# Two decoder layers on eight cores: the residual stream passes through TensorE, norms read PSUM, linear values go by pairs of chunks

## The chip, the cores and the metric

The kernel runs on one Trainium2 chip, on all eight of its cores, with one launch. The time is the device time in microseconds of the slowest core. The profile is one execution of the program, read on its slowest core (core 2 of 0 to 7). Every core holds one of the two batch rows whole: four cores compute the same row from beginning to end, and each of them writes a quarter of its 512 tokens.

## The reference

The input x is 2 x 512 tokens of 128 features, with a context of 77 tokens for each row. Six sublayers follow, each of them added to the stream after a layer norm of it:

```
x = x + L0_attn(norm(x))            # 16 heads of 8, 4 key heads, RMS norm and rotary, window of 32 keys, softmax, pair mix, Wo
x = x + L0_xattn(norm(x), ctx)      # softmax over 77 context tokens, Wo, bo
x = x + L0_ffn(norm(x))             # 128 -> 512, gelu, -> 128, b2
x = x + L1_attn(norm(x))            # silu(q), silu(k), rotary, causal LINEAR attention, gate, a norm of its own, Wo
x = x + L1_xattn(norm(x), ctx)      # as the first, with biases and a padding mask
x = x + L1_ffn(norm(x))             # base product + ONE of 8 adapters, chosen by the loss of 8 small autoencoders
```

The last sublayer encodes all 512 tokens of a row with eight experts, forms for each the mean squared error of its reconstruction, takes the expert with the least, and adds that expert's adapter. The losses need every token of the row, the output only the core's own quarter.

## The kernel before

The 512 tokens are two halves of 256 (b = 0, 1), each two chunks of 128. The halves have their own tiles and their own four of the eight PSUM banks, bank[b][0..3], of 512 columns each. While one half waits for a norm or an exponential, TensorE works for the other. All data are fp32, so each product and each transpose shows in the trace as two records, with two weight loads; zero products and masks are bf16.

There is no planner at run time: for each engine a list of calls is written out by hand, which is the order of its queue, and each call waits on counted semaphores. An engine never passes a waiting instruction. So what matters beside the durations is where a call stands in its engine's list.

The stream X[b] lies in SBUF. After each sublayer the output product writes two blocks of bank[b][1] (`output`, line 1283), VectorE adds them to X (`add_to_x`, line 784, once for both chunks), and then takes the norm: statistics of each chunk (`norm_stats`, line 770), mean and variance (`norm_moments`, 775), ScalarE's logarithm and exponential for the inverse root (459, 464), the normalisation of each chunk (`normalise`, 779), TensorE's transpose (`transpose_xn`, 1274), ScalarE's copy to xnT (474), and the next projection (1280). GpSimd adds the output biases to X after the normalisation (`add_bias`, 357), as the next addition demands. The one norm that reads PSUM is the inner norm of the linear attention, LN_GATE.

The linear attention works by chunks of 64 tokens, eight in a row (four in a half). Per chunk there are outer products of keys and values (`linear_states`, 1577), masked by head on VectorE (952) and summed from chunk to chunk by GpSimd (`sum_states`, 383); products of keys and queries (`linear_products`, 1591), masked by causality on VectorE (`causal`, 959, eight of 0.68 us); and the values (`linear_values`, 1608 the state's part, 1612 sixteen small products, one per head). Chunks of even number use rows 0 to 63 of the array, odd ones 64 to 127.

Zero products (`keep_warm`, 1262) multiply a zero tile into a bank that nobody reads; they do no work that the result needs. Fourteen stand at the start, before and while x arrives, and 26 in the lists later, fourteen of these among the linear values.

The encoders of the last sublayer take one bank for both chunks: a product with a row of ones lays the bias (`encoder_bias`, 1644), the encoder product adds to it (1649), and ScalarE applies relu for each chunk (589) once both are there. Then the gram products of hidden values and x (`gram`, 1660) sum over all tokens; the losses, the choice and the adapter follow.

## Time and profile before

| | |
|---|---|
| Median of 3 runs | 139.01 us (139.01 to 149.97) |
| The profiled execution | 138.74 us |
| Its span on core 2 | 137.0 us (the eight cores: 136.2 to 137.0) |
| Mean granted TensorE clock | 0.990 to 0.997 of 2.4 GHz |
| Busy: TensorE, VectorE, ScalarE, GpSimd | 122.5, 74.6, 67.0, 19.9 us |
| The chain that ended last, by engine | TensorE 70%, ScalarE 12%, VectorE 9%, DMA 4% |

The span runs from the first to the last instruction of the core; the run's own time is 1.74 us longer. The chain is followed back from the last instruction to what released each, so its shares say what the time is made of, while busy time says how much each engine did. All weights and inputs, 5.0 MB, are loaded in the first 22 us, and nothing moves later but the output.

### The profile page before, as it was taken

How to read it: one execution, taken by the hardware profiler on the slowest of the kernel's cores; microseconds unless marked ns; L12 is line 12 of the kernel's file. 1: busy time of each engine (PE TensorE's matmuls, PEld its weight loads, DVE VectorE, ACT ScalarE, POOL GpSimd, SP SyncE). 2: the span in 40 equal slices, each digit the busy share in tenths (PEclk: the TensorE clock that was granted, in tenths of full speed). 3: DMA queues.
4: the chain of work that ended last, by engine and by line, in shares of the span. 5: the costliest groups of instructions: out<-in, count | busy, mean ns of one | idle time of the engine just before them, and what ended most of it. 6: DMA issues, size and time to landing. Idle time of an engine off the chain costs nothing.

```text
span 137.0 us, 3491 instructions; the slowest of 8 cores (136.2 to 137.0 us)
## 1 busy us (share of the span) xinstructions
PE 122.5 (89%) x1424; PEld 78.2 (57%) x1424; DVE 74.6 (54%) x224; ACT 67.0 (49%) x149; POOL 19.9 (14%) x55
## 2 busy tenths in 40 slices
PE   5979998987897899999989996999689999989973
PEld 2357675955544345358777863686344646536752
DVE  0618979097585263415546978524849650453371
ACT  3226339369414515699768793002351348445330
POOL 8000000201001300200200065000022000038600
PEclk9999999999999999999999999999999999999997
DMA  2899960000000000000000000000000000000000
GB/s 65 176 291 331 370 227 10 5 0 5 2 0 5 0 0 0 5 0 0 0 0 0 5 0 7 0 5 5 0 0 0 5 0 0 5 2 0 0 0 19
DMA packets 2481, 5.29 MB, mean 39 GB/s; under 512 B 649, under 2 KB 1442, under 8 KB 2338
## 3 DMA queue, kind: packets, MB, share of 16 engines
q1 hardware_dynamic: 2466, 5.07, 12.0%
q8 instruction: 11, 0.18, 0.5%
q14 instruction: 4, 0.03, 0.1%
HBM read 5.01 MB, written 0.07 MB: 37 GB/s over the span
## 4 chain that ended last, share of the span: by engine, by line
PE 70%; ACT 12%; DVE 9%; DMA 4%; issue 2%; SPq 1%; DVEq 0%
PE banks L1280 9%; PE banks L1520 5%; PE banks L1456 5%; DMA pack_a<-in_pack_a 4%; PE banks L1510 4%; PE banks L1274 4%; PE banks L1612 3%; PE banks L1262 3%; PE banks L1348 3%; PE banks L1660 3%; PE banks L1477 3%; PE banks L1283 2%; ACT win_probs L502 2%; ACT win_exp L497 2%; PE banks L1372 2%
## 5 line engine op out<-in xcount | busy, mean ns | idle before, releaser
L907 DVE TENSOR_REDUCE shift<-banks 128x8 f32<-128x616 f32 x16 | 12.3, 795 | 7.7 <-PE banks L1456 7.7
L357 POOL TENSOR_TENSOR X<-X,rows 128x256 f32<-128x256 f32 x8 | 5.8, 726 | 73.3 <-DVE xn L779 56.0
L1262 PE MATMUL banks<-zeros 128*128 128x512 bf16 x40 | 13.0, 440 | 1.5 <-POOL zeros L323 1.5
L459 ACT ACTIVATE lnv<-mv,eps 128x2 f32<-128x2 f32 x14 | 4.1, 295 | 18.4 <-DVE mv L775 18.3
L1456 PE MATMUL banks<-k_heads,qx 32*128 32x308 f32 x64 | 9.3, 442 | 0.1
L779 DVE TENSOR_SCALAR xn<-X,mv,rstd 128x128 f32<-128x128 f32 x20 | 6.1, 341 | 5.4 <-ACT rstd L464 5.4
L770 DVE BATCH_NORM_STATS2 stats<-X 128x6 f32<-128x128 f32 x24 | 5.9, 283 | 4.6 <-DMA X<-in_x 4.3
L1274 PE MATMUL banks<-ident_sb,xn 128*128 128x128 f32 x24 | 6.4, 315 | 2.2 <-DVE xn L779 2.2
L1520 PE MATMUL banks<-probs,pack_b 128*32 128x256 f32 (+1 forms) x96 | 8.1, 387 | 0.3 <-ACT probs L526 0.3
L784 DVE TENSOR_TENSOR X<-X,banks 128x256 f32<-128x256 f32 x10 | 4.2, 419 | 7.4 <-PE banks L1283 6.0
L1262 PEld LDWEIGHTS banks<-zeros 128*128 128x128 bf16 x40 | 4.0, 113 | 6.8 <-issue 3.6
L841 DVE TENSOR_REDUCE shift_b<-banks 128x8 bf16<-128x512 f32 x8 | 5.2, 683 | 4.0 <-PE banks L1348 4.0
L919 DVE TENSOR_TENSOR oT<-banks,den_rT 128x256 f32<-128x256 f32 x4 | 1.7, 424 | 10.4 <-ACT den_rT L541 6.0
L1510 PE MATMUL banks<-probs,vx 128*32 128x256 f32 (+1 forms) x96 | 7.3, 382 | 0.0
L497 ACT ACTIVATE win_exp<-banks 128x512 f32<-128x512 f32 x8 | 4.5, 599 | 4.4 <-PE banks L1356 4.4
L1274 PEld LDWEIGHTS banks<-ident_sb,xn 128*128 128x128 f32 x24 | 3.1, 139 | 6.0 <-DVE xn L779 3.8
L474 ACT ACTIVATE xnT_row<-banks 128x256 f32<-128x256 f32 x10 | 3.8, 384 | 5.1 <-PE banks L1274 5.0
L1612 PE MATMUL banks<-win_probs,win_exp 64*32 64x64 f32 x256 | 5.2, 219 | 1.2 <-DVE win_probs L959 1.2
L526 ACT ACTIVATE probs<-banks,mask_col 128x512 f32<-128x512 f32 x8 | 4.8, 688 | 2.7 <-PE banks L1477 2.7
L446 ACT ACT_TABLE_LOAD x4 | 5.1, 1283 | 0.9 <-PEq L2039 0.8
L1456 PEld LDWEIGHTS banks<-k_heads,qx 32*128 32x128 f32 x64 | 4.3, 185 | 1.9 <-issue 1.1
L959 DVE TENSOR_TENSOR win_probs<-banks,pack_d 128x512 f32<-128x512 f32 x8 | 4.9, 679 | 0.5 <-PE banks L1591 0.5
(213 smaller groups left out, 267.8 us busy)
## 6 DMA issues: line engine op xcount, KB each, us to landing
pack_e<-in_pack_e SPq DMA_DIRECT2D x1, 1038.5 KB, 11.8
pack_b<-in_pack_b SPq DMA_DIRECT2D x1, 835.5 KB, 10.4
pack_a<-in_pack_a SPq DMA_DIRECT2D x1, 709.5 KB, 8.4
pack_c<-in_pack_c SPq DMA_DIRECT2D x1, 514.0 KB, 9.4
pack_d<-in_pack_d SPq DMA_DIRECT2D x1, 481.0 KB, 10.1
pack_a<-in_pack_a SPq DMA_DIRECT2D x1, 336.0 KB, 6.2
pack_m<-in_pack_m SPq DMA_DIRECT2D x1, 320.0 KB, 8.7
X<-in_x SPq DMA_DIRECT2D x2, 128.0 KB, 3.2
```

Source lines behind the costliest of these rows:

```text
L357: pool.tensor_tensor(X[b][:, :, :], X[b][:, :, :], rows[:, i, :].unsqueeze(1).broadcast_to([P, NC, P]), ALU.add).then_inc(biased[b], 1)
L497: act.activation(win_exp[b][:, g, :], bank[b][g][:, :], ACT.Exp, scale=SCALE).then_inc(exp_done[b], 1)
L770: dve.bn_stats(stats[b][:, c, :], norm_source(b, ln)[:, c, :]).then_inc(stats_done[b], 1)
L779: dve.tensor_scalar(norm_target(b, ln, c), norm_source(b, ln)[:, c, :], mv[b][:, c, 0:1], rstd[b][:, c:c + 1], ALU.subtract, ALU.mult).the ...
L907: dve.tensor_reduce(shift[b][:, c, 2 * i:2 * i + 2, 0:GH], banks[b][:, 2 * i:2 * i + 2, 0:GK].rearrange("p g (h k) -> p g h k", k=S2), AX. ...
L1262: pe.matmul(target[:, :], zeros[:, 0:P], zeros[:, :], start=True, stop=True)
L1274: mm = pe.transpose(bank[b][0][:, tok(c)], norm_target(b, ln, c), ident)
L1280: return pe.matmul(target, weights, xnT[b][:, NOW], start=True, stop=True)
L1456: mm = pe.matmul(bank[b][g][:, 0:GK], qx[b][group, tok(c)], k_heads[l][group, :, :].rearrange("p h s -> p (h s)"), start=(l == 0), stop=Tr ...
L1510: mm = pe.matmul(bank[b][1][WIN * g:WIN * (g + 1), 0:T], vx[l][rows_r, r, g, :], probs_of(b, l, r, g), start=(r == 0), stop=(r == NR - 1))
L1520: mm = pe.matmul(bank[b][0][WIN * g:WIN * (g + 1), 0:T], w("b", "same_head")[rows_r, WIN * n:WIN * (n + 1)], probs_of(b, l, r, g), start=( ...
L1612: mm = pe.matmul(dst[WIN * g:WIN * (g + 1), :], v_heads[b][r, n // 2, h, :], causal_p[b][r, n // 2, CH * h:CH * (h + 1)], start=(before[0] ...
```

## The change

Seven things change together.

- The residual is added on TensorE. Before each output product a product of the identity with X[b][:, c] opens the block (`residual`), and the output adds to it. The two chunks of a half now lie at the head of two banks (`OUT_BANK`), not in two blocks of one. There are five sublayers with this and four blocks in each: twenty identity products.
- The norms read the stream from PSUM, each chunk's statistics as soon as that chunk's output is there. X is written back to SBUF afterwards by `keep_stream`, which adds the output bias on the way (for the norm ahead of the linear attention it only copies). `add_to_x`, `add_cross`, `add_ffn` and GpSimd's `add_bias` are gone; products that reuse those banks wait for the copy.
- `linear_values` takes a pair of chunks: the state products of both, and then the sixteen heads with the even and the odd chunk in turn. `linear_states` likewise takes even and odd chunks in turn.
- The encoders of the two chunks get a bank each, with a bias product of 256 columns for each, and relu starts when its own chunk is there.
- Layer 1's context keys, values and the expert products move to other banks, for room.
- The order of calls is another on all engines.
- Zero products behind the start are 19 and not 26. They stand three at the start of the attention, one in layer 0, three and three and one in the linear attention, one, two, one and one in the second cross attention, two and one at the encoders.

The core of the diff:

```diff
-        KV_BANKS = ((bank[1][2], bank[1][3]), (bank[0][2], bank[0][3]))
+        KV_BANKS = ((bank[1][2], bank[1][3]), (bank[0][3], bank[0][3][:, S2 + NR:512]))
...
-        ADDED = {LN_ATT0: 0, LN_X0: 1, LN_F0: 2, LN_ATT1: 3, LN_X1: 4, LN_F1: 5}
+        ADDED = {LN_X0: 1, LN_F0: 2, LN_ATT1: 3, LN_X1: 4, LN_F1: 5}
+        OUT_BANK = {LN_X0: 1, LN_F0: 2, LN_ATT1: 1, LN_X1: 2, LN_F1: 2}
+        ROW_OF = {LN_X0: 0, LN_F0: 1, LN_X1: 2, LN_F1: 3}
...
-            def add_bias(b, i, ln):
...
-                pool.tensor_tensor(X[b][:, :, :], X[b][:, :, :],
-                                   rows[:, i, :].unsqueeze(1).broadcast_to([P, NC, P]),
-                                   ALU.add).then_inc(biased[b], 1)
...
+            def stream(b, ln):
+
+                return banks[b][:, OUT_BANK[ln]:OUT_BANK[ln] + NC, 0:P]
+
             def norm_source(b, ln):
-                return by_block(bank[b][1]) if ln == LN_GATE else X[b]
+                if ln == LN_ATT0:
+                    return X[b]
+                return by_block(bank[b][1]) if ln == LN_GATE else stream(b, ln)
...
-                    dve.wait_ge(x_new[b], ADDED[ln])
+                    dve.wait_ge(out_ps[b], NC * (ADDED[ln] - 1) + c + 1)
...
-            def add_to_x(b, i, count):
-                dve.wait_ge(out_ps[b], count)
-                dve.tensor_tensor(X[b][:, :, :], X[b][:, :, :], by_block(bank[b][i]), ALU.add).then_inc(x_new[b], 1)
+            def keep_stream(b, ln):
+
+                dve.wait_ge(out_ps[b], NC * ADDED[ln])
+                if ln == LN_ATT1:
+                    dve.tensor_copy(X[b][:, :, :], stream(b, ln)).then_inc(x_new[b], 1)
+                else:
+                    if ln == LN_X0:
+                        dve.wait_ge(rows_in, 16)
+                    elif ln == LN_X1:
+                        dve.wait_ge(bv_added, 1)
+                    dve.tensor_tensor(X[b][:, :, :], stream(b, ln),
+                                      rows[:, ROW_OF[ln], :].unsqueeze(1).broadcast_to([P, NC, P]), ALU.add
+                                      ).then_inc(x_new[b], 1)
...
-            def output(b, c, weights):
-                mm = pe.matmul(bank[b][1][:, tok(c)], oT[b][:, tok(c)], weights, start=True, stop=True)
-                if c == NC - 1:
-                    mm.then_inc(out_ps[b], 1)
+            def out_block(b, ln, c):
+
+                return bank[b][OUT_BANK[ln] + c][:, 0:P]
+
+            def residual(b, ln, c):
+
+                if ln == LN_X0:
+                    if c == 0:
+                        pe.wait_ge(pv_copied[b], 2)
+                    else:
+                        pe.wait_ge(o_done[b], 2)
+                elif ln == LN_F0:
+                    pe.wait_ge(xexp_done[b], NPROB)
+                elif ln == LN_ATT1:
+                    pe.wait_ge(gelu_done[b], c + 1)
+                elif ln == LN_X1:
+                    pe.wait_ge(lin_dve[b], GATED_DVE)
+                else:
+                    pe.wait_ge(xexp_done[b], 2 * NPROB)
+                if ADDED[ln] > 1:
+                    pe.wait_ge(x_new[b], ADDED[ln] - 1)
+                pe.matmul(out_block(b, ln, c), ident, X[b][:, c, :], start=True, stop=False, skip_group_check=True)
+
+            def output(b, ln, c, weights):
+                pe.matmul(out_block(b, ln, c), oT[b][:, tok(c)], weights, start=False, stop=True, skip_group_check=True
+                          ).then_inc(out_ps[b], 1)
...
+            def linear_values(b, m):
+
+                if m == 0:
...
+                dst = [bank[b][2 + odd][:, q_block(m, CH)] for odd in range(2)]
+                for odd in range(2):
+                    from_b, from_n = before_chunk(b, 2 * m + odd)
...
                 for i in range(4):
                     for g in range(4):
                         h = 4 * g + i
-                        mm = pe.matmul(dst[WIN * g:WIN * (g + 1), :], v_heads[b][r, n // 2, h, :],
...
+                        for odd in range(2):
+                            r = slice(CH * odd, CH * odd + CH)
+                            mm = pe.matmul(dst[odd][WIN * g:WIN * (g + 1), :], v_heads[b][r, m, h, :],
...
-            def encoder_bias(b):
+            def encoder_bias(b, c):
...
-                pe.matmul(bank[b][1][:, :], ones[0:1, :], b_enc[0:1, :].unsqueeze(1).broadcast_to([1, NC, NE * EH]),
+                pe.matmul(bank[b][1 + 2 * c][:, 0:NE * EH], ones[0:1, :], b_enc[0:1, :],
```

How the lists move is told by three places. In the names, xn is the normalised stream before its transpose, ident_sb the identity, and a row with x2 or more stands for so many instructions in a row.

TensorE, the linear values of both halves: 1608 and 1634 are the states' part, 1612 and 1641 the heads, 1262 and 1255 the zero products, 1621 and 1651 the transposes of the gated output. Before, the first five of the eight calls:

```order
L1612 MATMUL banks<-win_probs,win_exp 32x64 x16
L1262 MATMUL banks<-zeros 128x512 x6
L1608 MATMUL banks<-qT,state 128x64
L1612 MATMUL banks<-win_probs,win_exp 32x64 x16
L1608 MATMUL banks<-qT,state 128x64
L1612 MATMUL banks<-win_probs,win_exp 32x64 x16
L1262 MATMUL banks<-zeros 128x512 x3
L1608 MATMUL banks<-qT,state 128x64
L1612 MATMUL banks<-win_probs,win_exp 32x64 x16
L1262 MATMUL banks<-zeros 128x512 x2
L1608 MATMUL banks<-qT,state 128x64
L1612 MATMUL banks<-win_probs,win_exp 32x64 x16
```

After the change, all of them:

```order
L1634 MATMUL banks<-qT,state 128x64
L1641 MATMUL banks<-win_probs,win_exp 32x64 x32
L1255 MATMUL banks<-zeros 128x512 x3
L1634 MATMUL banks<-qT,state 128x64 x2
L1641 MATMUL banks<-win_probs,win_exp 32x64 x32
L1634 MATMUL banks<-qT,state 128x64 x2
L1641 MATMUL banks<-win_probs,win_exp 32x64 x32
L1651 MATMUL banks<-ident_sb,xn 128x128 x2
L1634 MATMUL banks<-qT,state 128x64 x2
L1641 MATMUL banks<-win_probs,win_exp 32x64 x32
L1255 MATMUL banks<-zeros 128x512
```

Eight calls of sixteen head products became four of thirty-two, the state products stand in twos, and of the fourteen zero products among them (eleven are in the rows of before, three stand farther on) three are left; a fourth comes behind the last.

VectorE, the end of the linear attention and the norm of layer 1's cross attention: 784 is the addition to X, 783 the copy of the stream, 770 and 761 the statistics, 775 and 766 the moments, 779 and 770 the normalisation, 907 and 908 the maxima of the scores. Before:

```order
L770 BN_STATS stats<-banks 128x6 x2
L784 TENSOR_TENSOR X<-X,banks 128x256
L775 BN_AGGR mv<-stats 128x2 x2
L770 BN_STATS stats<-X 128x6 x2
L775 BN_AGGR mv<-stats 128x2 x2
L779 TENSOR_SCALAR xn<-banks,mv,rstd 128x128 x2
L779 TENSOR_SCALAR xn<-X,mv,rstd 128x128 x2
L784 TENSOR_TENSOR X<-X,banks 128x256
L770 BN_STATS stats<-X 128x6 x2
L775 BN_AGGR mv<-stats 128x2 x2
L907 TENSOR_REDUCE shift<-banks 128x2x4
L779 TENSOR_SCALAR xn<-X,mv,rstd 128x128 x2
```

After the change:

```order
L761 BN_STATS stats<-banks 128x6 x2
L766 BN_AGGR mv<-stats 128x2 x2
L761 BN_STATS stats<-banks 128x6 x2
L766 BN_AGGR mv<-stats 128x2 x2
L770 TENSOR_SCALAR xn<-banks,mv,rstd 128x128 x4
L783 TENSOR_TENSOR X<-banks,rows 128x256
L761 BN_STATS stats<-banks 128x6 x2
L783 TENSOR_TENSOR X<-banks,rows 128x256
L766 BN_AGGR mv<-stats 128x2 x2
L770 TENSOR_SCALAR xn<-banks,mv,rstd 128x128 x2
L908 TENSOR_REDUCE shift<-banks 128x2x4 x4
```

The statistics of half 1 no longer have an addition ahead of them; the copy stands behind them, ahead of the moments, and the first maximum has gone behind both normalisations.

TensorE, the second half's scores in layer 0's cross attention: 1456 and 1478 are the scores for the maxima, 1463 and 1485 the transposes of the maxima, 1473, 1477, 1495 and 1499 the scores, 1488, 1492, 1510 and 1514 the scores of the left keys, 1510 and 1532 the values, 1520 and 1542 the sums. Before (here 1510 is the values):

```order
L1456 MATMUL banks<-k_heads,qx 128x308 x4
L1488 MATMUL banks<-shiftT,less_head 128x256 x2
L1492 MATMUL banks<-qx,k_heads 52x256 x4
L1456 MATMUL banks<-k_heads,qx 128x308 x2
L1520 MATMUL banks<-probs,pack_b 32x256 x4
L1456 MATMUL banks<-k_heads,qx 128x308 x2
L1520 MATMUL banks<-probs,pack_b 32x256 x4
L1510 MATMUL banks<-probs,vx 32x256 x4
L1463 MATMUL banks<-ident_sb,shift 128x128 x2
L1520 MATMUL banks<-probs,pack_b 32x256 x4
L1510 MATMUL banks<-probs,vx 32x256 x4
L1473 MATMUL banks<-shiftT,less_head 128x256 x4
```

After the change (here 1510 is the left scores):

```order
L1478 MATMUL banks<-k_heads,qx 128x308 x4
L1542 MATMUL banks<-probs,pack_b 32x256 x4
L1532 MATMUL banks<-probs,vx 32x256 x4
L1478 MATMUL banks<-k_heads,qx 128x308 x4
L1510 MATMUL banks<-shiftT,less_head 128x256 x2
L1514 MATMUL banks<-qx,k_heads 52x256 x4
L1485 MATMUL banks<-ident_sb,shift 128x128 x2
L1542 MATMUL banks<-probs,pack_b 32x256 x4
L1495 MATMUL banks<-shiftT,less_head 128x256 x4
L1499 MATMUL banks<-qx,k_heads 128x256 x4
L1495 MATMUL banks<-shiftT,less_head 128x256 x4
L1499 MATMUL banks<-qx,k_heads 128x256 x4
```

Between the pairs of maxima scores stand now one run of sums and one of values, where the left scores and two runs of sums separated them; between the transposes and the scores at the end one run is left of two.

## Rows read from the trace of the kernel before

**Rows 1.** The page, parts 1 and 2: busy us; granted clock in forty slices.
```profile
PE 122.5 (89%) x1424; PEld 78.2 (57%) x1424; DVE 74.6 (54%) x224; ACT 67.0 (49%) x149; POOL 19.9 (14%) x55
PEclk9999999999999999999999999999999999999997
```

**Rows 2.** Groups by form: busy us, mean ns of one | idle before, releaser.
```profile
L784 DVE TENSOR_TENSOR X<-X,banks 128x256 f32<-128x256 f32 x10 | 4.2, 419 | 7.4 <-PE banks L1283 6.0 <-PE banks L1536 1.4
L357 POOL TENSOR_TENSOR X<-X,rows 128x256 f32<-128x256 f32 x8 | 5.8, 726 | 73.3 <-DVE xn L779 56.0 <-DVE hx L779 17.3
L770 DVE BATCH_NORM_STATS2 stats<-X 128x6 f32<-128x128 f32 x24 | 5.9, 283 | 4.6 <-DMA X<-in_x 4.3
L770 DVE BATCH_NORM_STATS2 stats<-banks 128x6 f32<-128x128 f32 x4 | 1.0, 289 | 1.6 <-PE banks L1621 1.6
L779 DVE TENSOR_SCALAR xn<-X,mv,rstd 128x128 f32<-128x128 f32 x20 | 6.1, 341 | 5.4 <-ACT rstd L464 5.4
L779 DVE TENSOR_SCALAR xn<-banks,mv,rstd 128x128 f32<-128x128 f32 x4 | 1.5, 405 | 0.6 <-ACT rstd L464 0.6
L526 ACT ACTIVATE probs<-banks 128x512 f32<-128x512 f32 x8 | 4.4, 601 | 1.2 <-PE banks L1477 1.2
L1644 PE MATMUL banks<-b_enc,ones 1*128 1x512 f32 x4 | 2.2, 640 | 0.0
L1372 PE MATMUL banks<-win_probs,v_win 64*32 64x128 f32 x128 | 2.5, 274 | 0.4 <-ACT win_probs L502 0.4
```

**Rows 3.** Timeline of VectorE, 36 to 52 us: start us, us, what.
```profile
40.29 0.80 DVE L907 TENSOR_REDUCE shift<-banks 128x8 f32<-128x616 f32 x1 [0.44 <-PE banks L1456]
...
47.13 1.50 DVE L907 TENSOR_REDUCE shift<-banks 128x8 f32<-128x616 f32 x2 [3.32 <-PE banks L1456]
...
50.20 0.80 DVE L907 TENSOR_REDUCE shift<-banks 128x8 f32<-128x616 f32 x1 [0.50 <-PE banks L1456]
```

**Rows 4.** Chain of waits, whole span: start us, us, what.
```profile
50.15 0.57 PE banks L1520 x8
50.72 0.43 PE banks L1510 x8
...
52.52 0.32 PE banks L1473 x4
...
62.08 0.44 PE banks L1283 x4
...
101.19 0.48 ACT qx L520
...
118.11 0.64 PE banks L1283 x4
```

**Rows 5.** Timeline of ScalarE: start us, us, what.
```profile
60.73 1.86 ACT L545 ACTIVATE oT_raw<-banks,pack_c 128x256 f32<-128x256 f32 x4
```

**Rows 6.** Chain of waits, 84 to 96 us: shares of the stretch, then pieces.
```profile
by line: PE banks L1612 39.7%; PE banks L1262 29.6%; PE banks L1608 11.4%; DVE win_probs L959 10.1%; PE banks L1621 5.8%; DVE xn L969 2.9%; issue 2.6%; DVEq L968 0.2%
...
85.15 0.65 PE banks L1612 x32
85.80 1.40 PE banks L1262 x6
...
87.37 0.58 PE banks L1612 x32
87.95 0.36 PE banks L1608 x2
...
94.58 0.62 PE banks L1612 x32
```

**Rows 7.** Waits: engine line waited for: us, times, longest.
```profile
PEld banks L1280 <- issue: 3.2, 7, 1.0
```

**Rows 8.** Timeline of TensorE at the start.
```profile
1.49 5.14 PE L1262 MATMUL banks<-zeros 128*128 128x512 bf16 x14 [1.49 <-POOL zeros L323]
...
1.89 0.15 PEld L1262 LDWEIGHTS banks<-zeros 128*128 128x128 bf16 x1 [0.28 <-issue]
```

407 lines of the change are left out of this document (208 added, 199 removed).

## The prediction

> **What bounds the kernel now.** I read the page first. TensorE holds nine tenths of the span, the other engines about half of it or less, and the granted clock is at its full 2.4 GHz but for the last slice [rows 1]. A busy TensorE is not one at its peak, so this says where the chain runs, not that the chain is arithmetic. The chain of waits says what the time is: pieces of TensorE work, and between two sublayers a norm that runs through VectorE, ScalarE, VectorE and TensorE again. In the groups by form the reader is to see two things. Each sublayer ends in an addition X<-X,banks of 419 ns on which the norm's statistics wait, ten of them [rows 2]; and GpSimd waited 73.3 us for its eight bias additions, which therefore block nothing and are worth nothing by themselves [rows 2]. In the stretch of the linear values the chain is TensorE alone, and 29.6% of twelve microseconds there are zero products [rows 6].
>
> All sums are made against the profiled execution: 138.74 us with a span of 137.0, so 1.74 lie around the span and are kept. The median of the runs is 139.01, 0.27 more.
>
> **The change, in the order of time.** I follow the new order of calls with the durations of the old rows and say at each stage how much earlier its end comes than before.
>
> *Prices first.* A residual product is one fp32 product of 128x128; two such products take 0.44 us [rows 4], so 0.22 each and 4.4 for twenty. Against it stand 26 zero products that become 19, at 1.40 / 6 = 0.23 each [rows 6], and an encoder bias whose 512 columns were made for each half in two records of 640 ns, and whose halves are now made apart, as many columns in all [rows 2]: nothing. VectorE loses ten additions and gains ten copies of the same form, off the chain. A normalisation that reads PSUM takes 405 ns instead of 341, a statistic 289 instead of 283 [rows 2]: two of each on a chain make 0.14 longer, against 0.42 saved, 0.28 net per norm, a little more where the first chunk's statistic starts before the second chunk's product ends. The Trainium skill (Perfetto Trace Analysis, Optimizing Scalar/DVE Operations) puts a VectorE instruction's overhead at about 60 ns on SBUF and 125 on PSUM, which would give each statistic 65 ns more too. By that, an estimate, a norm would save 0.12 less; the row of the statistics, 6 ns, decides for me.
>
> *Up to 27 us: nothing.* The window scores of half 0 start some 0.6 us sooner, since the mean squares of half 1 stand behind them, but ScalarE's logarithm and root of half 1 now fall among the window exponentials and take it back. Three more zero products lie where TensorE waits for the first weights. Bounds: 0.3 either way.
>
> *27 to 52.5 us: 2.5 earlier.* The fourth maximum of half 0 waited 0.44 us for its scores [rows 3], because an output transpose and a zero product stood ahead of them; now they stand ahead of it. The norm of half 1 saves 0.28 more, and its copy passes ahead of one exponential of 601 ns [rows 2], of which I count 0.38. That is 1.1. Then the four maxima of half 1: they ran from 47.13 to 51.00 for 4 x 0.80 of work (less, as two in a row take 1.50) [rows 3]; the left scores and a run of sums now stand behind the pairs and not between, and some 0.8 of the waits go. Of the sums and values that TensorE did between the last maximum and the scores at 52.52 (0.57 + 0.43 twice [rows 4]), all but one run of 0.57 is pushed behind or was done before: 0.6 more with the queue.
>
> *52.5 to 60.7: 1.3 lost again.* What was pushed behind, and four residual products (0.88), now stand ahead of the first half's output, and the sums' logarithm and inverse of half 1 ahead of the copy that the table load follows. The first gelu, at 60.73 before [rows 5], comes 1.2 earlier. This is where the gain of the stage before meets TensorE's whole load.
>
> *60.7 to 85.15: 0.7 more, 1.9 in all.* The stage alternates between table loads and norms; the two norms ahead of the linear attention save 0.28 each and overlap, and interleaved chunk states and one query rotation moved behind them give the rest.
>
> *85.15 to 95.2, the linear values: 3.0 more, 4.9 in all.* The chain runs from 85.15 to 94.58 + 0.62 = 95.20, 10.05 us, all TensorE [rows 6]. Of the twelve microseconds 29.6%, 3.55, are the fourteen zero products. Three remain inside: 0.7. That is 2.85 gone; the state products, which stood one before each chunk, now stand two before a pair, and give 0.1. I take the pair at twice one chunk: 32 records in 0.58 are 18 ns each [rows 6]. The nearest row for products that use both halves of the rows is the window values, which stream twice the columns [rows 2] and run at the same pace in the chain, so neither row says that alternating the halves makes it faster. Bounds: 0, and half of eight times 0.58, 2.3 faster. VectorE has the causal products of half 1 done 2.4 us after those of half 0, and the first two pairs and zeros take longer, so nothing new waits there; that is the cover, and if it goes the run ends no sooner than VectorE.
>
> *95.2 to 101.2: 0.6 more, 5.5 in all.* Here the addition lay openly on the chain, and both halves' statistics queue behind it; two norms at 0.28. The first cross query of layer 1, at 101.19 [rows 4], comes 5.5 earlier.
>
> *101.2 to the end: nothing more.* Two further zero products and four residual products (1.3) against the additions ahead of the last norms (0.6) and an encoder that no longer waits for both chunks. At the output of half 0, 118.11 [rows 4], still 5.5. In the last norm ScalarE now does the logarithm and root of half 1 ahead of the copy of half 0, which delays the encoders of half 0 by about what the others gain. The last gram products end 5.5 earlier, and the tail is the same.
>
> *An allowance.* My working lets every product follow its forerunner at once. TensorE's weight loads waited for issue alone seven times for 3.2 us at the projections [rows 7], 0.46 each. Twenty new products break runs at new places; I take two such waits, 0.9. So 138.74 - (2.5 - 1.3 + 0.7 + 3.0 + 0.6) + 0.9 = 134.1.
>
> **Rivals.**
>
> *The residual products lie on the chain.* TensorE works in order, and an output can't follow before its residual, which waits for the stream to be copied. For it: nine tenths busy, and the stage from 52.5 where I find it myself. Against it: most stand where TensorE waits for a norm anyway. I have counted 2.2 of their 4.4 us as on the path; were the rest on it too, and a copy of 0.42 waited for twice, the time is 134.1 + 2.2 + 0.84 = 137.1: no change that can be told.
>
> *The pairs run faster than two chunks.* Half of what the bound allows, 1.2, and no issue waits: 132.0.
>
> *The clock falls, and the kernel is slower than before.* Place: the linear values and the norm after them. TensorE waits over a microsecond there for the causal products, and eleven of fourteen zero products go. What the lower level costs stands at the start: a weight load came each 0.15 + 0.28 = 0.43 us for a zero product, the pace of 1.2 GHz (the granted clock reads full there, but ten at this pace and four at the other make up the 5.14), against 0.23 later [rows 6, 8]. The Trainium skill (TensorE: Matmul & The Clock Gate, Why this matters for your kernels) says that gaps between bursts throw the clock back; the trace shows no such fall outside the ends [rows 1]. If all of the linear run, 7.1 us, and half of the 6.0 from 95.20 to the query at 101.19 were TensorE at half pace, the time would be 134.1 + 7.1 + 3.0 = 144.2. It ends slower by over 2% only if more than 7.7 of those 10.1 are lost, so three quarters of the stretch must fall. For it speaks that fourteen fillers were there; against it that the run gets denser in real products, and that residual products fill gaps of the norms.
>
> **How the numbers follow.** This kernel's measurement tells about 2% from no change, 2.8 us: faster is below 136.2, slower above 141.8. My forecast's own case, 132.5 to 136.2: 0.67. Faster pairs or no allowance, 130.5 to 132.5: 0.13. Residuals on the chain, or an order that gains less than my working, 136.2 to 141.8: 0.13. The clock: 0.07, nearly all slower. The predicted time is 134.1. The range, from 131.4 (allowance unneeded and 1.8 of the pairs' bound) to 137.3 (the first rival), leaves out about 0.06 below and 0.12 above. Faster 0.80, same 0.13, slower 0.07.
>
> **What would show it.** In the new trace: zero products 33 with the fourteen of the start; statistics with no addition ahead; the linear values' run near 7.1 us and starting near 83.3, which is the largest term; the scores of half 1 in layer 0 near 50, the first gelu near 59.5; the query of layer 1 near 95.7 and the output of half 0 near 112.6. Wrong would be a granted clock under 0.97 on most cores, a linear run above 8.5, weight loads that wait for the copy X<-banks, or a second half in layer 0 whose gain is gone by the first gelu.

## The result

The changed kernel takes 135.49 us (median of 4 runs, 135.47 to 135.51), the kernel before 139.07 beside it: a ratio of 0.974 [0.972, 0.976], **faster by 3.6 us**. Forecast were 134.1, a range of 131.4 to 137.3, and faster with 0.80. Side and range held; the gain was 3.6 and not 4.9, and it did not come together from the parts that I had named. Executions over 1.5% above the fastest of their kernel, or with a whole die at a lower granted clock, as the 149.97 us of the kernel before, are left out of every ratio.

The page of after (of core 2, one of the three cores at 133.3 us), its busy time, TensorE and granted clock by slices, and the groups that answer to [rows 1, 2]:

```profile
span 133.3 us, 3556 instructions; the slowest of 8 cores (131.6 to 133.3 us)
...
PE 120.0 (90%) x1452; PEld 82.9 (62%) x1461; DVE 75.8 (57%) x224; ACT 65.7 (49%) x149; POOL 14.1 (11%) x47
...
PE   5989999999788699999999998798789999999973
...
PEclk9999999999999999999999999999999999999995
...
L761 DVE BATCH_NORM_STATS2 stats<-banks 128x6 f32<-128x128 f32 x24 | 6.4, 297 | 8.5 <-PE banks L1299 5.1
L770 DVE TENSOR_SCALAR xn<-banks,mv,rstd 128x128 f32<-128x128 f32 x20 | 7.2, 405 | 3.9 <-ACT rstd L449 3.8
...
L1296 PE MATMUL banks<-X,ident_sb 128*128 128x128 f32 x40 | 7.3, 283 | 0.0
```

TensorE is as busy a share as before, the chain is as much TensorE's (70%), and the clock is full but for the end. Seven zero products and ten additions have gone; forty records of the residual are new (two to a product). The statistics wait for the output product (L1299) itself.

Where the time went, by the same marks in both profiled executions (138.74 and 135.51 us; core 2 before, core 3 after). "Earlier" is summed from the start.

| mark | before | after | earlier | this stage | forecast |
|---|---|---|---|---|---|
| first window maximum, half 1 | 27.14 | 27.66 | -0.5 | -0.5 | 0 |
| cross scores, half 1, layer 0 | 52.45 | 51.09 | 1.4 | +1.9 | +2.5 |
| first gelu | 60.73 | 60.57 | 0.2 | -1.2 | -1.3 |
| first linear value | 85.15 | 84.56 | 0.6 | +0.4 | +0.7 |
| last linear value ends | 95.16 | 90.64 | 4.5 | +3.9 | +3.0 |
| first cross query, layer 1 | 101.19 | 97.04 | 4.2 | -0.4 | +0.6 |
| output of half 0, layer 1 | 118.04 | 113.72 | 4.3 | +0.2 | 0 |
| the choice of experts | 132.76 | 128.96 | 3.8 | -0.5 | 0 |
| the span ends | 137.0 | 133.3 | 3.7 | -0.1 | 0 |
| the run's own time | 138.74 | 135.51 | 3.2 | -0.5 | 0 |

The forecast also kept 0.9 back for waits for issue at the new products. They are there, from the waits of core 3:

```profile
PEld banks L1296 <- issue: 1.1, 3, 0.4
```

But all such waits of the weight loads together are no longer than before, 17.6 us against 18.6, so nothing was added by them, and the sum came near for another reason: the stages that came out worse than forecast took what was kept back.

**The start.** Timeline of TensorE and ScalarE, core 3 (start, length, instruction, count, idle time before and what ended it):

```profile
7.59 0.39 PE L1267 MATMUL banks<-ident_sb,xn 128*128 128x128 f32 x2
7.81 0.81 PE L1255 MATMUL banks<-zeros 128*128 128x512 bf16 x3
8.01 0.38 ACT L459 ACTIVATE xnT_row<-banks 128x256 f32<-128x256 f32 x1 [1.69 <-PE banks L1267]
8.29 0.20 ACT L449 ACTIVATE rstd<-lnv 128x2 f32<-128x2 f32 x1
9.01 0.56 PE L1267 MATMUL banks<-ident_sb,xn 128*128 128x128 f32 x2 [0.39 <-DVE xn L770]
9.40 0.88 PE L1273 MATMUL banks<-xnT_row,pack_a 128*128 128x256 f32 x3
```

The inverse root of half 1 (8.29) stands behind the copy of half 0 on ScalarE, the transposes of half 1 (9.01) wait for it, and the first projection (9.40) stands behind them on TensorE. It began at 8.00 before. On every core of after it begins 1.8 us behind the first transpose. The three zero products are not the cause. They lie in TensorE's wait, and in the kernel without them (below, "No zero products behind the start") the same 1.8 us pass. Core 3 of that kernel:

```profile
7.42 0.38 PE L1267 MATMUL banks<-ident_sb,xn 128*128 128x128 f32 x2
8.12 0.20 ACT L449 ACTIVATE rstd<-lnv 128x2 f32<-128x2 f32 x1
8.84 0.56 PE L1267 MATMUL banks<-ident_sb,xn 128*128 128x128 f32 x2 [1.04 <-DVE xn L770]
9.23 0.44 PE L1273 MATMUL banks<-xnT_row,pack_a 128*128 128x256 f32 x1
```

The order is not the whole delay either. The first transpose stands behind the fourteen zero products of the start, and these ended at 6.3 us on core 0 of after and at 7.75 on core 3, since on core 3 all of them came at 0.43 us each and on core 0 only the first half did. On core 0 the projection began at 7.98.

**The linear values.** Weight loads of TensorE, core 3: L1634 the states of a pair, L1641 its 64 head records.

```profile
86.16 0.63 PEld L1634 LDWEIGHTS banks<-qT,state 128*128 128x128 f32 x4
86.86 0.70 PEld L1641 LDWEIGHTS banks<-win_probs,win_exp 64*32 64x32 f32 x64
87.65 0.52 PEld L1634 LDWEIGHTS banks<-qT,state 128*128 128x128 f32 x4
88.23 0.70 PEld L1641 LDWEIGHTS banks<-win_probs,win_exp 64*32 64x32 f32 x64
89.02 0.20 PEld L1651 LDWEIGHTS banks<-ident_sb,xn 128*128 128x128 f32 x2
```

From 88.23 to 89.02 are 0.79 us for 64 records, 12.3 ns each; before, 0.58 for 32 are 18 [rows 6]. The run takes 6.1 us and not the 7.1 of the forecast.

**Behind them** the norm's chain lies open. VectorE and TensorE, core 3:

```profile
90.88 0.73 DVE L770 TENSOR_SCALAR xn<-banks,mv,rstd 128x128 f32<-128x128 f32 x2 [0.60 <-ACT rstd L449]
91.34 0.33 PE L1267 MATMUL banks<-ident_sb,xn 128*128 128x128 f32 x1 [0.38 <-DVE xn L770]
91.51 0.40 PE L1296 MATMUL banks<-X,ident_sb 128*128 128x128 f32 x2
91.74 0.27 PE L1267 MATMUL banks<-ident_sb,xn 128*128 128x128 f32 x1
```

Before, this transpose stood straight behind the last linear value (95.09). Now TensorE waits for it (0.38 us). A residual also stands between the two transposes; that this costs nothing is shown below.

### The profile page after: what moved, and what is told of

The parts are those of the page before. It is cut to its first block, busy times and chain, and to the rows that moved or that the text cites. A ratio compares the mean times of both kernels' runs of the same rounds, so it can differ in the third digit from the quotient of the medians.

```text
span 133.3 us, 3556 instructions; the slowest of 8 cores (131.6 to 133.3 us)
## 1 busy us (share of the span) xinstructions
PE 120.0 (90%) x1452; PEld 82.9 (62%) x1461; DVE 75.8 (57%) x224; ACT 65.7 (49%) x149; POOL 14.1 (11%) x47
## 4 chain that ended last, share of the span: by engine, by line
PE 70%; ACT 15%; DVE 11%; issue 2%; POOL 1%; DVEq 0%; POOLq 0%
PE banks L1273 8%; PE banks L1255 6%; PE banks L1478 4%; PE banks L1532 4%; PE banks L1542 4%; PE banks L1267 4%; PE banks L1368 3%; PE banks L1696 3%; PE banks L1499 3%; ACT win_probs L487 3%; PE banks L1299 2%; PE banks L1296 2%; PE banks L1560 2%; ACT win_exp L482 2%; DVE win_probs L952 2%
## 5 line engine op out<-in xcount | busy, mean ns | idle before, releaser
L1255 PE MATMUL banks<-zeros 128*128 128x512 bf16 x26 | 9.7, 507 | 2.0 <-POOL zeros L325 1.6
L761 DVE BATCH_NORM_STATS2 stats<-banks 128x6 f32<-128x128 f32 x24 | 6.4, 297 | 8.5 <-PE banks L1299 5.1
L770 DVE TENSOR_SCALAR xn<-banks,mv,rstd 128x128 f32<-128x128 f32 x20 | 7.2, 405 | 3.9 <-ACT rstd L449 3.8
L1478 PE MATMUL banks<-k_heads,qx 32*128 32x308 f32 x64 | 8.6, 441 | 0.6 <-ACT qx L505 0.6
L376 POOL TENSOR_TENSOR state<-state 128x128 f32<-128x128 f32 x6 | 2.8, 474 | 44.8 <-DVE state L945 44.5
L920 DVE TENSOR_TENSOR oT<-banks,den_rT 128x256 f32<-128x256 f32 x4 | 1.7, 424 | 10.2 <-ACT den_rT L526 9.3
L1296 PE MATMUL banks<-X,ident_sb 128*128 128x128 f32 x40 | 7.3, 283 | 0.0
L1542 PE MATMUL banks<-probs,pack_b 128*32 128x256 f32 (+1 forms) x96 | 6.9, 383 | 0.0
L1296 PEld LDWEIGHTS banks<-X,ident_sb 128*128 128x128 f32 x40 | 5.9, 194 | 1.2 <-issue 1.1
L511 ACT ACTIVATE probs<-banks 128x512 f32<-128x512 f32 x8 | 4.5, 602 | 2.6 <-PE banks L1499 2.6
```

Of the source, the lines that this page charges most:

```text
L511: act.activation(probs[b][:, NG * r + 2 * k:NG * r + 2 * k + 2, :], banks[b][:, 2 * k:2 * k + 2, T * r:T * (r + 1)], ACT.Exp, bias=mask_co ...
L761: dve.bn_stats(stats[b][:, c, :], norm_source(b, ln)[:, c, :]).then_inc(stats_done[b], 1)
L770: dve.tensor_scalar(norm_target(b, ln, c), norm_source(b, ln)[:, c, :], mv[b][:, c, 0:1], rstd[b][:, c:c + 1], ALU.subtract, ALU.mult).the ...
L1255: pe.matmul(target[:, :], zeros[:, 0:P], zeros[:, :], start=True, stop=True)
L1296: pe.matmul(out_block(b, ln, c), ident, X[b][:, c, :], start=True, stop=False, skip_group_check=True)
L1478: mm = pe.matmul(bank[b][g][:, 0:GK], qx[b][group, tok(c)], k_heads[l][group, :, :].rearrange("p h s -> p (h s)"), start=(l == 0), stop=Tr ...
```

## The experiments

Ratios are to the kernel before, run on the same chip. The time is that of the slowest core, and cores differ by up to 1.7 us in the profiled run of after, so I read stages inside a core. They repeat well: from the first linear value to ScalarE's first cross query, 16.03 or 16.04 us on all eight cores of before, and 12.48 on core 3 of after.

### The start undone

```diff
-            keep_warm(bank[1][0], 3)      # after the first transposes
-            shift_room(1)                 # GpSimd, ahead of zero_operand()
             zero_operand()
+            shift_room(1)
...
-            copy_xnT(0, LN_ATT0)          # ScalarE
             ln_root(1, LN_ATT0)
+            copy_xnT(0, LN_ATT0)
```

> The changed kernel with its start undone in three places: no three zero products after the first transposes, GpSimd clears the zero operand first, ScalarE takes the root of half 1 ahead of the copy of half 0. Theory A (the late start stands on the chain to the end): the first projection, at 9.4 to 9.6 us in the changed kernel's profile, comes back to 8.0 or earlier, the first maximum of half 1 to 27.2 or earlier, and the time falls by 0.5 to 1.0 us, to 134.5 to 135.0. Rival B (the delay is absorbed by ScalarE and VectorE before 27 us, and the first maximum of half 1 is late for another reason, the new order of the window products): the projection comes back, the maximum stays at 27.6, the time at 135.5.

134.71 us, 0.967 [0.963, 0.972]. Theory A holds: every core's first projection comes at 7.3 to 7.9 (8.0 to 9.4 in after), the first maximum of half 1 at 26.07 to 26.47 (26.2 to 27.7). The three edits were not run apart. The zero products can be ruled out, as shown above; that it is ScalarE's order is read from the chain of waits, and GpSimd's order moves the first zero product from 1.64 us to 1.39. **This version beats both kernels**, by 0.8 us against the changed one.

Then something else sets the pace. VectorE's first operation on the rotation tables, and the first maximum, core 2 of this kernel:

```profile
9.70 0.29 DVE L794 TENSOR_SCALAR mix_blocks<-pack_a 128x128 f32<-128x128 f32 x1 [2.66 <-DMA pack_a<-in_pack_a]
26.07 1.29 DVE L842 TENSOR_REDUCE shift_b<-banks 128x8 bf16<-128x512 f32 x2 [1.19 <-PE banks L1368]
```

and core 3 of the kernel called "the ends" below, on another chip:

```profile
11.11 0.29 DVE L794 TENSOR_SCALAR mix_blocks<-pack_a 128x128 f32<-128x128 f32 x1 [3.57 <-DMA pack_a<-in_pack_a]
27.48 1.29 DVE L842 TENSOR_REDUCE shift_b<-banks 128x8 bf16<-128x512 f32 x2 [1.24 <-PE banks L1368]
```

Both differ by 16.37 us, and so do the other cores of the two profiles but one (16.52, where VectorE waited for the last transfer, as told under "The tail"). In after the maximum comes 18.25 behind the first projection (cores 0 to 3: 7.98 to 26.23, 9.05 to 27.30, 9.24 to 27.49, 9.40 to 27.66), in before 19.1 (8.00 to 27.14, 7.19 to 26.29). So the new order gains 0.9 here, the late projection costs 1.4, and that is the -0.5 of the table. Where the projection is in time the tables' transfer decides.

### Pairs alone, zero products alone

Two kernels made from before. One has `linear_values` by pairs, with all fourteen zero products at 9, 2 and 3:

```diff
-            linear_values(0, 0) ... linear_values(1, 3)   # eight chunks
+            linear_values(0, 0)                           # four pairs, as in the change
+            keep_warm(bank[0][0], 9)
...
```

> The kernel before with the linear values by pairs of chunks alone: all fourteen zero products of that stretch stay, at 9, 2 and 3 between the pairs. Theory A (a product whose forerunner used the other half of the rows follows in 12.3 ns and not in 18): the run of the linear values, 10.05 us, becomes 8.5 to 8.9, and the time falls by 1.0 to 1.5 us to 137.6 to 138.1. Rival B (12.3 ns is not from the alternation): run 10.0, time 139.0. Rival C (the pairs are faster, but the norm of half 0 behind them is then what is waited for): run 8.5, the cross query of layer 1 hardly sooner, time 138.5 or more.

The other has before's chunks and three zero products instead of fourteen, between the second and the third:

```diff
-            keep_warm(bank[0][0], 6)
             linear_values(0, 1)
+            keep_warm(bank[0][0], 3)
             linear_values(0, 2)
-            keep_warm(bank[0][0], 3)
...
```

> The kernel before with three zero products instead of fourteen in the linear values, nothing else. Theory A (eleven at 0.23 us all lie on the chain, no other engine is waited for): 2.5 us less, 136.5. Rival B (the norm of half 0, gated values, transposes, statistics, is uncovered): the run of the linear values is 2.5 shorter, the cross query of layer 1 comes only 1.5 to 2.0 sooner, time 137.1 to 137.6. Rival C (the clock falls for want of fillers): granted clock under 0.97 in the records there and time 139 or more.

Nearly every run of either had single cores at a lower clock (137.86 us is the one run without, of the pairs; 137.15 of the zeros), so no ratio is given. In cores at full clock:

| from the first linear value | last one ends | first cross query |
|---|---|---|
| before | 10.01 | 16.04 |
| pairs alone | 8.36 | 14.71 |
| eleven zero products fewer | 8.00 | 14.02 |
| both and the rest (after) | 6.1 | 12.48 |

Pairs are worth 1.33, of 1.65 in the run itself: part of rival C. Eleven zero products are worth 2.02, less than the 2.5 of 0.23 each, and nothing of it is given back. Together 3.35 of the 3.56 us of this stage. The whole change gained 3.6 us, so the residual on TensorE, the norms from PSUM and the new order come to little in sum. No run has the residual products or the norms from PSUM by themselves, so what they are worth is not measured; the runs below price parts of them.

And **the clock rival is real in that kernel**. TensorE of core 3, then core 0, without the eleven (stretch, its length, busy time, records, granted clock, share of the DMA engines, GB/s):

```profile
83.00:86.00 3.00, 1.79 (x82) 1.00 0.02 5
86.00:89.00 3.00, 3.00 (x54) 0.58 0.00 0
89.00:92.00 3.00, 3.00 (x68) 0.50 0.02 5
95.00:98.00 3.00, 3.00 (x54) 0.50 0.02 5
98.00:101.00 3.00, 2.58 (x10) 0.64 0.00 0
```

```profile
83.00:86.00 3.00, 1.79 (x82) 1.00 0.02 5
86.00:89.00 3.00, 3.00 (x92) 1.00 0.03 5
```

The same work at the same time: one core falls to the lower level (1.2 GHz) behind the wait for the causal products and stays there for 13.7 us, the other does not. The fallen core's span is 139.7 against 134.6. The kernel's time is the slowest of eight cores, so this costs the whole gain. The pairs alone show falls too, at 27 to 34 us in one core and at 121 to 128 in two, and in six of seven runs. These are places where its instructions are those of the kernel before, of which only two in the 54 runs beside the experiments show a single core at such a clock (0.962). Why the pairs bring falls there stays open; fillers among the linear values can't be the only thing that decides. The changed kernel has as few fillers there and did not fall in its four runs: its clock was 0.984 or more on every core.

### The order within a pair

```diff
-                for i in range(4):
-                    for g in range(4):
-                        h = 4 * g + i
-                        for odd in range(2):
+                for odd in range(2):
+                    for i in range(4):
+                        for g in range(4):
+                            h = 4 * g + i
```

> The changed kernel with the sixteen products of the even chunk before the sixteen of the odd one in each pair, everything else as it is. Theory A (alternating the row halves is what makes 12.3 ns per record of 18): each pair takes 1.15 us instead of 0.79, the run of the linear values 7.4 instead of 6.0, and the time rises by 1.0 to 1.5 us to 136.5 to 137.0. Rival B (the pace comes from something else, as the state products ahead of both or the absence of zero products): no change, 135.5. Rival C (the pace is from alternation but the norm of half 0 is what ends last): pairs slower by 0.37 each, the time up by 0.5 at most.

0.976 [0.970, 0.982], which doesn't tell it from the change. The stage takes 12.89 and not 12.48. Weight loads of core 0:

```profile
87.64 0.52 PEld L1634 LDWEIGHTS banks<-qT,state 128*128 128x128 f32 x4
88.23 0.83 PEld L1641 LDWEIGHTS banks<-win_probs,win_exp 64*32 64x32 f32 x64
89.16 0.20 PEld L1651 LDWEIGHTS banks<-ident_sb,xn 128*128 128x128 f32 x2
```

and of the kernel with eleven zero products fewer, two chunks one by one:

```profile
87.59 0.30 PEld L1608 LDWEIGHTS banks<-qT,state 128*128 128x128 f32 x2
87.95 0.49 PEld L1612 LDWEIGHTS banks<-win_probs,win_exp 64*32 64x32 f32 x32
88.53 0.30 PEld L1608 LDWEIGHTS banks<-qT,state 128*128 128x128 f32 x2
88.90 0.49 PEld L1612 LDWEIGHTS banks<-win_probs,win_exp 64*32 64x32 f32 x32
89.48 0.20 PEld L1621 LDWEIGHTS banks<-ident_sb,xn 128*128 128x128 f32 x2
```

Two chunks one by one are 1.89 us (87.59 to 89.48), a pair with its halves one after the other 1.52, a pair that alternates 1.37. So my theory A was mostly wrong: alternating gives 0.15 of the 0.52, and 0.37 go with the two changes fewer between the state products and the small head products (0.59 against 0.73 us for the state products, 0.93 against 1.16 for the head products).

### Residual products twice

```diff
+                pe.matmul(out_block(b, ln, c), ident, X[b][:, c, :], start=True, stop=False, skip_group_check=True)
                 pe.matmul(out_block(b, ln, c), ident, X[b][:, c, :], start=True, stop=False, skip_group_check=True)
```

> The changed kernel with each of its twenty residual products issued twice (the second overwrites the first): 20 x 0.22 = 4.4 us more of TensorE work, at the places where the residuals stand. Theory A (the residual products lie on the chain, as where one stands ahead of an output whose operand is ready): 139.9. Theory B (the prediction's count, half of them on the chain): 2.2 more, 137.7, and most of it between the scores of half 1 in layer 0 and the first gelu, and after the first output of layer 1. Theory C (they fill waits): under 136.3. The checkpoints by stage say where.

138.53 us, 0.995 [0.993, 0.997]: 3.0 more than the change, of 4.4, between theories A and B. By stage against after (core 0): to the scores 0.5, to the gelu 0.5, to the first linear value 0.6, to the query 0.7, the rest to the choice 0.8. The 0.7 is 0.4 to 0.8 by core, as some cores wait for instructions within the linear values. The prediction's 2.2 was too little, and it had none of it in the first, the third and the fourth of these. Strictly this is the price of twenty more; the first twenty may have filled more waits.

### Both statistics late

```diff
-                    dve.wait_ge(out_ps[b], NC * (ADDED[ln] - 1) + c + 1)
+                    dve.wait_ge(out_ps[b], NC * ADDED[ln])
```

> The changed kernel, but both chunks' norm statistics wait for the second chunk's output product, as they did for the addition before. Theory A (the early statistic is part of the gain): the two output products end about 0.25 us apart and a statistic takes 0.29, so each norm ends 0.2 later, and with some eight norms on the chain the time rises by 1.0 to 1.6, to 136.5 to 137.1. Rival B (the second chunk bounds the norm anyway, or VectorE is not free when the first is ready): 135.5 to 135.8.

137.98 us, 0.987 [0.981, 0.993], 1.7 above the change by the ratios, with single cores at a lower clock in three of its four runs (in the profiled one core 4, at 98 us). So I go by a core at full clock. On core 1 it is 0.34, 0.20, 0.95, 0.21 and 0.14 for the same stages, 1.8 in all: more than theory A, and half of it in the stage between gelu and linear values. The prediction called this "a little more"; it is half as much as the whole gain.

### No zero products behind the start

```diff
-            keep_warm(...)      # all nineteen behind start_warm()
```

> The changed kernel without its nineteen zero products after the fourteen of the start. Theory A (the clock holds, since the changed kernel's products are denser than before's): those that stood on the chain go, three after the first transposes (0.8 to 1.3 us), four in the linear values (0.9), three ahead of the encoders (0.7), and the time falls by 2.0 to 2.7, to 132.8 to 133.5. Theory B (the clock falls, as in the kernel before with eleven fewer zero products, where two of eight cores ran at 0.50 from 87 to 99 us): single cores with a granted clock of 0.96 or less, and the slowest core, which is the time, at 137 or more. Where it falls tells which fillers are needed.

138.97 us, 0.995 [0.991, 1.000]. Theory B. The cores' spans and clocks, in one run:

```profile
core 0: 136.8 us, clock 0.933
core 1: 131.4 us, clock 0.999
core 2: 134.0 us, clock 0.970
...
core 5: 130.9 us, clock 1.000
```

TensorE on core 2, by stretches:

```profile
92.00:96.00 4.00, 2.92 (x15) 1.00 0.00 0
96.00:100.00 4.00, 3.07 (x26) 0.83 0.00 0
100.00:104.00 4.00, 3.86 (x28) 0.50 0.01 4
104.00:108.00 4.00, 3.34 (x44) 0.82 0.00 0
```

On core 5, which never fell, the kernel from the first maximum to the choice takes 100.2 us against 101.3 in after: sixteen zero products lie on the chain for 1.1 (the three of the start stand ahead of this stretch and cost nothing). Five of the other cores fell between 96 and 108 us, where three products stood among the first maxima of layer 1, and core 0 at 84 to 95 and again from 101. From the maximum to the choice the fallen cores take some 1.5 to 5.7 us longer than core 5, and the slowest core sets the time. So the nineteen cost about 1.1 and are worth some 3 in the time (a ratio of 0.995 against 0.974).

### The tail

```diff
             own_base()
+            keep_warm(bank[0][1], 3)
             own_up()
```

with the start undone.

> The changed kernel with its start undone (as in e1_start) and three zero products of 0.23 us in the tail, between the base product and the last products, where TensorE waits 0.90 us for the chosen experts. Theory A (in the cores whose clock falls at 128 us the last eight products take 1.87 and not 1.16 us, since TensorE idles ahead of them): every core's eight take 1.16, the slowest core's span falls from 132.5 to 131.9, and the time from 134.71 to about 134.1. Rival B (the fall comes from an earlier gap, so that these fillers are too late): 134.7. Rival C (the fillers end after the choice and delay the last products): 134.8 or more.

Without it, eight last products on core 7 of the kernel with the start undone, and the output behind them:

```profile
128.34 1.87 PE L1734 MATMUL banks<-pack_e,mids_s 128*128 128x128 f32 x8
130.25 0.29 DVE L1063 TENSOR_TENSOR x_out<-x_own,banks 128x128 f32<-128x128 f32 x1 [1.78 <-PE banks L1734]
```

With it they take 1.16 on every core, and the choice is followed by the end in 4.1 us everywhere (4.1 to 4.9 without). But in five of six runs a whole die had a lower clock, and the one that is left, 136.39 us, is longer: inconclusive as a time. Two of its cores, 6 and 7, are 1.6 us or more behind the rest, and the trace shows why. VectorE, core 6:

```profile
26.69 0.17 DVE L1014 CAST conn<-conn_i 128x8 f32<-128x8 int32 x1 [2.94 <-DMA pack_e<-in_pack_e]
...
28.14 1.28 DVE L842 TENSOR_REDUCE shift_b<-banks 128x8 bf16<-128x512 f32 x2
```

The change also moved the routing table (`route_table`) ahead of the window maxima of half 1, from 33 us to about 24. It needs pack_e, the last transfer of all. Where that lands after 24 us, VectorE stands still, for 2.94 us here, and the first maximum follows 1.44 us behind. In the changed kernel's own profile one core waits, 0.27, and with the start undone two, 0.51 and 1.38. I had not seen this wait in the diff.

### Residuals moved, the ends, and all together

Three kernels with the start undone. The first moves the residual products of the inner norm to before each half's first transpose, in place of one zero product. "The ends" takes away the zero products ahead of the encoders and the gram products and fills the tail. The third does all of it.

```diff
             linear_values(1, 1)
-            keep_warm(bank[0][0], 1)
+            residual(0, LN_X1, 0)
+            residual(0, LN_X1, 1)
             transpose_xn(0, LN_GATE, 0)
...
-            keep_warm(bank[1][0], 2)      # ahead of encoder_bias(0, 1)
-            keep_warm(bank[0][0], 1)      # ahead of gram(0, 0)
```

> The start undone as in e1_start, and in the norm after the linear values the residual products moved to where TensorE waits for the norm: both of half 0 ahead of its first transpose (in place of the one zero product there), both of half 1 ahead of its first transpose. Theory A (a residual between two transposes delays the affine copy that waits for both): from the end of the linear values to the first cross query of layer 1 0.4 to 0.6 us less (11.77 us from the first linear value to the query in the changed kernel, 11.3 here), time about 134.2 against 134.71. Rival B (VectorE's queue of two norms sets the pace there): query at most 0.1 earlier, 134.7. Rival C (the clock, since a zero product goes): single cores under 0.98 between 92 and 105 us, 136 or more.

> The start undone, the three zero products ahead of the encoders and gram products taken away, and three put into the tail, where TensorE waits for the chosen experts. Theory A (TensorE bounds from the second output of layer 1 to the gram products, so the zeros there are paid in full): from the output of half 0 to the last gram product 0.7 us less than the 12.8 us of the changed kernel, and the tail from the choice to the end 4.1 us in every core: 133.7 to 134.0. Rival B (ScalarE's copies bound that stretch): 134.5. Rival C (the clock falls after the outputs): single cores at 0.97 or less and 136 or more.

> All of these together: the start undone, the residual products of the norm after the linear values moved, no zero products ahead of the encoders, three in the tail. If the gains add: 134.71 - 0.5 - 0.7 - 0.1 to 0.3, so 133.2 to 133.4. If the stretches hide one another: 133.7 or more. If one of the fillers taken away held the clock: over 135 with single cores at a lower granted clock.

0.971 [0.967, 0.974], 0.971 [0.967, 0.974] and 0.972 [0.966, 0.978]; medians 135.32, 135.25 and 136.54. None beats the start alone, and none can be told from it. Moved residuals: 12.46 on core 2 against 12.48, and 12.75 on core 0, where TensorE waited 0.72 us for instructions inside the linear values. With the start alone core 4 had such a wait too (0.79) and took 12.73, so the place of the residuals makes no difference. Rival B. The ends: from the output of half 0 to the choice 14.93 us against 15.24, so 0.3 of the 0.7 forecast, and a tail of 4.1. The gain is there in every core and goes under in the start: the tables landed at 10.3 to 11.1 us here and at 9.7 to 10.1 with the start alone, and pack_e was waited for in four cores of the ends and five of the last. The last also had single cores at a clock of 0.975 to 0.987 in three of its six runs, which is what its third expectation said for fillers that held the clock.

### Later loads held back

```diff
+            sp.wait_ge(tables_in, 16)
             sp.dma_start(ctxT[:, :], d["ctxT"]).then_inc(ctx_in, 16)
```

in the kernel of the ends.

> The kernel of e9_ends, and SyncE issues the loads behind the mask pack (context, pack_b and all that follow) only once the second part of pack_a has landed, on which VectorE's first operation of the rotation waits. In e1_start and e9_ends every core's first maximum of half 1 comes 16.37 us after that landing (9.70 + 16.37 = 26.07, 11.11 + 16.37 = 27.48), so the landing is the chain's start there. Theory A (the later loads share the queues with it and delay it): it lands by 9.3 in every core, VectorE then waits for the projection at 9.7 to 9.9, the first maximum comes at 25.6 to 26.2 in all cores, and the time is 133.7 to 134.2. Rival B (its own packets set its time): landing at 10 to 11 as before, 134.7 to 135.3. Rival C (pack_b comes so late that the context's keys, at 18.1, wait): the maximum at 27 or later, 135 or more.

138.24 us, 0.987 [0.983, 0.991]. None of the three was right as put. The tables landed at 9.3 to 10.2 us. That is sooner than in the ends (10.3 to 11.1), but no sooner than in the kernel of the tail on a third chip (9.4 to 10.2) with the loads as they were, so theory A is not shown. The context's keys did not wait. But every later load began 4 us later, and pack_e landed at 24.4 to 27.6. VectorE, core 5:

```profile
27.59 0.17 DVE L1015 CAST conn<-conn_i 128x8 f32<-128x8 int32 x1 [4.05 <-DMA pack_e<-in_pack_e]
```

TensorE starved behind it, and in five cores its clock fell at 28 to 36 us. On core 4, where VectorE waited 0.82 for pack_e, the maximum still came 16.37 behind the tables; on core 5, with 4.05, it came 19.38 behind. So pack_e's landing bounds the start from about 25 us on, shown by making it worse. The cure, the routing table back behind the maxima, was not tried.

## Why the prediction was right and where it was wrong

- **Side and range: right**, and so the main mechanism, that the linear values give most.
- **Up to 27 us, 0: -0.5, for a reason that it does not have.** The order gave 0.9, more than the 0.6 written; against it the first projection came 1.4 later. The failed step is one that the sum lacks: in the first norm ScalarE's inverse root of half 1 went behind the copy of half 0, with the transposes of half 1 ahead of the first projection. The prediction looked for ScalarE's loss among the window exponentials. Its step on the three zero products held, since they do lie in a wait, if for the normalised stream and not for weights. Undoing the start gave 0.8 us of time.
- **27 to 52.5, 2.5: 1.9.** Residuals on the chain, which I counted at none here, cost up to 0.5; early statistics gave 0.3.
- **52.5 to 60.7, -1.3: -1.2.** Right as a sum; the residuals are on the chain here, as it said, but twice as many cost 0.5 more where 0.88 was counted.
- **60.7 to 85.15, 0.7: 0.4.** Mis-sized in two terms that mostly cancel: residuals cost up to 0.6, early statistics gave 0.95.
- **Linear values, 3.0: 3.9.** The term of the pair was mis-sized. I took it at twice one chunk with a bound of 2.3 for something better; it was 1.65 in the run. The cause that I had in mind, alternating halves, is the lesser part. Zero products were over-sized, 2.85 against 2.0 for eleven. The two errors pull against each other, and that the stage came out within 1 us is luck in part. The second rival, faster pairs, came true in this stage, and the other stages took its gain.
- **95.2 to the query, 0.6: -0.4.** The failed step: with the run of half 1 shorter, the inner norm of half 0 is no longer covered. I had written "that is the cover" only of VectorE's causal products. That the pairs alone kept 1.33 of 1.65 shows 0.3 of it; doubled residuals cost 0.7.
- **The end, 0: -0.5,** and the ends' kernel shows 0.3 of that to be zero products. Around the span 0.46 more: 2.2 us in every version made from the change, 1.75 in those made from before. Nothing in the traces says what it is; open.
- **The first rival, residuals on the chain**: half true, 3.0 for twenty more against my 2.2 and its 4.4. It lowered the gain and did not undo it.
- **The clock rival**: did not come in this kernel. Without the fillers single cores fell: in before at the forecast's place (two cores, 86 to 100 us), in after one core there and five later, between 98 and 106. Its size was too large: the fallen core of before took 19.2 us from the first linear value to the query against 14.0, so 5.2 were lost where the rival had put 10.1. A chance of 0.07 was small for something that eleven or nineteen zero products bear on. The Trainium skill (TensorE: Matmul & The Clock Gate, Why this matters for your kernels) says that gaps between bursts throw the clock back. In before without the eleven two cores fell behind 1.21 us of idle time and six with the same idle time did not, so in these runs the gap alone does not decide.
- **Statistics from PSUM**: 283 to 297 ns, the normalisation 341 to 405, as priced [rows 2]. The Trainium skill (Perfetto Trace Analysis, Optimizing Scalar/DVE Operations) puts PSUM's overhead at some 65 ns more; the normalisation's 64 agree, the statistics' 14 do not.

## What to carry to other kernels

When a stretch gets shorter, look first for what it was hiding, and when an operation moves forward in a queue, look for the last transfer that it reads. Price fillers by the slowest core: taking them out wins on a core whose clock holds and loses on the one whose clock falls. Fewer changes between two kinds of small product can be worth more than the order inside them.

## What the hardware showed

- Sixty-four small products (K = 64, M = 32, 64 columns, fp32) took 0.79 us with the row halves alternating and 0.93 one half after the other; one change from them to the full-height state products and back fewer went with 0.37 us less.
- Of eight cores with the same instructions and the same gap, two fell to half clock and six did not. In the two kernels with fewer or no fillers a fallen core stayed down for 3.4 to 13.7 us while TensorE was 97 to 100% busy.
- The same transfer (709 KB, the second part of pack_a) was waited for until 9.7 us on one chip and 11.1 on another. With the later loads held back, on a third chip, it was 9.3 to 10.2, within the spread of the chips.
- The first fourteen zero products, the same on every core, took 4.7 us on core 0 and 6.1 on core 3 of one execution: they came at 0.43 us each at first and at 0.22 later, and the moment of the change differs by core.
